# A selective scan with a two-tap convolution and a second output buffer, its 32 units spread over 8 sampling tiles instead of 12

### What is the reference?

```python
# layer 0 (inputs: 4096 pixels, channels in chunks of 32, inner width 64, 16 states)
xz = x @ in_proj_w.T
xc, z = jnp.split(xz, 2, axis=-1)
xc = silu(causal_depthwise_conv4(xc, conv_w) + conv_b)
x_dbl = xc @ x_proj_w.T
dt, Bc, Cc = jnp.split(x_dbl, [DT_RANK, DT_RANK + D_STATE], axis=-1)
dt = jax.nn.softplus(dt @ dt_proj_w.T + dt_proj_b)
# for each state: h = exp(dt * A) * h + dt * B * xc;  y = sum over states of C * h;  y = (y + D * xc) * silu(z) @ out_proj_w.T
...
# layer 1: for every pixel, 16 groups x 9 taps, four bilinear corners each
samp = v00 * (wx0 * wy0 * m00)[..., None] + v01 * (wx1 * wy0 * m01)[..., None] + v10 * (wx0 * wy1 * m10)[..., None] + v11 * (wx1 * wy1 * m11)[..., None]
out = jnp.sum(samp * mk[..., None], axis=3)
```

### What was edited?

The convolution's four taps are taken two at a time: the input stretch is loaded twice, into partitions 0 to 63 and, shifted by one pixel, into partitions 64 to 127, so that each of two products of depth 128 does two taps. The two products are issued in two portions (`conv`, `conv_rest`). `ps_c` gets two buffers; TensorE issues the B and C products of a step one step ahead, before the sum of the step before, also across the border of two units. The product `dtx` moves from the softplus to the end of the unit. The 32 units are placed before 8 sampling tiles, four each, instead of before 12 tiles, so that 24 tiles instead of 20 of each combined phase take the one-hot path.

```diff
...
 EPS = 1e-5
 D_CONV = 4
+TAP_PAIRS = D_CONV // 2
 LEFT = D_CONV - 1
 XN_ROW = LEFT + L
...
-    wx = s.sb("wx", [PAIR, P])
-    conv_row = s.sb("conv_row", [PAIR, D_CONV, P])
-    wconv = s.sb("wconv", [PAIR, D_CONV, P])
+    wx = s.sb("wx", [2 * PAIR, P])
+    conv_row = s.sb("conv_row", [2 * PAIR, TAP_PAIRS, P])
+    wconv = s.sb("wconv", [2 * PAIR, TAP_PAIRS, P])
     wz = s.sb("wz", [PAIR, P])
     wdt_in = s.sb("wdt_in", [2 * DT_RANK, P])
     wdt_out = s.sb("wdt_out", [2 * DT_RANK, P])
...
     a_exp = s.sb("a_exp", [P, STATES])
     a_neg = s.sb("a_neg", [P, STATES])
-    xnc = s.sb("xnc", [PAIR, 2, LEFT + SCAN])
+    xnc = s.sb("xnc", [2 * PAIR, 2, LEFT + SCAN])
+    one_on = slice(PAIR, 2 * PAIR)
     xc = s.sb("xc", [P, 2, SCAN])
     zs = s.sb("zs", [P, 2, SCAN])
     dt = s.sb("dt", [P, 2, SCAN])
...
     yout = s.sb("yout", [PAIR, 2, SCAN])
     ps_stage = s.ps("ps_stage", [P, SUB, BANK])
     drive = s.ps("drive", [P, 2, BANK])
-    ps_c = s.ps("ps_c", [P, SUB, BANK])
+    ps_c = s.ps("ps_c", [P, 2, BANK])
     ps_y = s.ps("ps_y", [P, SUB, BANK])
     weights_loaded = s.sem("weights_loaded")
...
                          (wdt_out, w["wdt_out"]), (wbc, w["wbc"]), (wout, w["wout"]), (pick_wide, w["pick"]),
                          (ident, w["ident"]), (col, w["col"]), (a_log, w["a_log"])):
             sp.dma_start(dst[:] if dst is not pick_wide else dst, src).then_inc(weights_loaded, 16)
-        sp.dma_start(xnc[:, 0, :], xn[bass.ds(image * C, PAIR), 0:LEFT + SCAN]).then_inc(xn_loaded[0], 16)
+        sp.dma_start(xnc[0:PAIR, 0, :], xn[bass.ds(image * C, PAIR), 0:LEFT + SCAN]).then_inc(xn_loaded[0], 16)
+        sp.dma_start(xnc[one_on, 0, 0:LEFT + SCAN - 1],
+                     xn[bass.ds(image * C, PAIR), 1:LEFT + SCAN]).then_inc(xn_loaded[0], 16)
         def unit(r, c, last_round):
             m = r * SCANS + c + 1
...
             sp.wait_ge(yout_ready, m)
             row = image * C + r * PAIR + (PAIR if c == SCANS - 1 else 0)
-            sp.dma_start(xnc[:, 1 - j, :],
+            sp.dma_start(xnc[0:PAIR, 1 - j, :],
                          xn[bass.ds(row, PAIR), nxt * SCAN:nxt * SCAN + LEFT + SCAN]).then_inc(xn_loaded[1 - j], 16)
+            sp.dma_start(xnc[one_on, 1 - j, 0:LEFT + SCAN - 1],
+                         xn[bass.ds(row, PAIR), nxt * SCAN + 1:nxt * SCAN + LEFT + SCAN]).then_inc(xn_loaded[1 - j], 16)
             sp.wait_ge(yout_ready, m + 1)
             sp.dma_start(ym[bass.ds(image * C + r * PAIR, PAIR), c * SCAN:(c + 1) * SCAN],
                          yout[:, j, :]).then_inc(stored[j], 16)
...
             sp.wait_ge(carried, STATES * (PAIRS * SCANS + 1))
             for j in range(2):
                 sp.wait_ge(stored[j], 16 * (PAIRS * SCANS // 2 + 1))
-            sp.wait_ge(xn_loaded[0], 16 * (PAIRS * SCANS // 2 + 1))
+            sp.wait_ge(xn_loaded[0], 32 * (PAIRS * SCANS // 2 + 1))
         return None, unit, end
     def stage_count(r, c):
-        return r * SCANS + c + 1, (r * (SCANS // 2) + c // 2 + 1) * 16
+        return r * SCANS + c + 1, (r * (SCANS // 2) + c // 2 + 1) * 32
     def tensor(pe):
         pe.wait_ge(weights_loaded, 16 * 11)
         nc.tensor.matmul(ps_stage[:, 0, 0:P], wdt_in[:, :], wdt_out[:, :], start=True, stop=True).then_inc(wdt_product, 1)
-        pe.wait_ge(weights_made, D_CONV + 1)
+        pe.wait_ge(weights_made, TAP_PAIRS + 1)
         pe.wait_ge(pick_made, 1)
         def conv(r, c):
             n, loaded = stage_count(r, c)
             pe.wait_ge(xn_loaded[c % 2], loaded)
             pe.wait_ge(yout_ready, n - 1 if r is not 0 or c else 1)
-            for b in range(SUB):
-                for k in range(D_CONV):
-                    last = nc.tensor.matmul(ps_stage[:, b, :], wconv[:, k, :],
-                                            xnc[:, c % 2, k + b * BANK:k + (b + 1) * BANK], start=k == 0,
-                                            stop=k == D_CONV - 1)
-            last.then_inc(conv_ready, 1)
+            nc.tensor.matmul(ps_stage[:, 0, :], wconv[:, 0, :], xnc[:, c % 2, 0:BANK], start=True, stop=False)
+
+        def conv_rest(r, c):
+            nc.tensor.matmul(ps_stage[:, 0, :], wconv[:, 1, :], xnc[:, c % 2, 2:2 + BANK], start=False,
+                             stop=True).then_inc(conv_ready, 1)
         def gate(r, c):
             n, _ = stage_count(r, c)
             pe.wait_ge(xc_ready, n)
             for b in range(SUB):
                 last = nc.tensor.matmul(ps_stage[:, b, :], wz[:, :],
-                                        xnc[:, c % 2, LEFT + b * BANK:LEFT + (b + 1) * BANK], start=True, stop=True)
+                                        xnc[0:PAIR, c % 2, LEFT + b * BANK:LEFT + (b + 1) * BANK], start=True,
+                                        stop=True)
             last.then_inc(z_ready, 1)
         def step_size(r, c):
...
                                         start=n == 0, stop=n == STATES - 1)
             last.then_inc(summed, 1)
-        for part in (conv, gate, step_size, inputs, outputs):
+        def give_input(r, c, n):
+            pe.wait_ge(scanned, (r * SCANS + c) * STATES + n + 1 + DA_SLOTS - 2)
+            spread(drive[:, n % 2, :], n, 0, c % 2).then_inc(b_ready, 1)
+
+        def give_output(r, c, n):
+            if r is not 0 or c or n:
+                pe.wait_ge(read_ready, (r * SCANS + c) * STATES + n)
+            spread(ps_c[:, n % 2, :], n, 1, c % 2).then_inc(c_ready, 1)
+
+        for part in (conv, conv_rest, gate, step_size, inputs, outputs):
             part(0, 0)
+        pe.wait_ge(mid_ready, 2)
+        pe.wait_ge(low_ready, 2)
+        give_input(0, 0, 0)
+        give_output(0, 0, 0)
         def unit(r, c, last_round):
-            pe.wait_ge(mid_ready, (r * SCANS + c + 1) * 2)
-            pe.wait_ge(low_ready, (r * SCANS + c + 1) * 2)
-            for n in range(STATES):
-                q = (r * SCANS + c) * STATES + n + 1
-                pe.wait_ge(scanned, q + DA_SLOTS - 2)
-                spread(drive[:, n % 2, :], n, 0, c % 2).then_inc(b_ready, 1)
-                pe.wait_ge(read_ready, q)
-                spread(ps_c[:, 0, :], n, 1, c % 2).then_inc(c_ready, 1)
-                if n:
-                    add_up(r, c, n - 1)
-                for at, part in ((1, conv), (3, gate), (5, step_size), (7, inputs), (11, outputs)):
+            u = r * SCANS + c + 1
+            for n in range(STATES - 1):
+                give_input(r, c, n + 1)
+                give_output(r, c, n + 1)
+                for at, part in ((0, conv), (1, conv_rest), (3, gate), (5, step_size), (7, inputs), (11, outputs)):
                     if n == at:
                         part(r, c + 1)
+                add_up(r, c, n)
+            pe.wait_ge(mid_ready, u * 2 + 1)
+            pe.wait_ge(low_ready, u * 2 + 1)
+            give_input(r, c + 1, 0)
             add_up(r, c, STATES - 1)
-            pe.wait_ge(rest_ready, (r * SCANS + c + 2) * 2)
-            pe.wait_ge(gated_ready, r * SCANS + c + 2)
+            pe.wait_ge(mid_ready, u * 2 + 2)
+            pe.wait_ge(low_ready, u * 2 + 2)
+            give_output(r, c + 1, 0)
+            pe.wait_ge(rest_ready, u * 2 + 2)
+            pe.wait_ge(gated_ready, u + 1)
             for b in range(SUB):
                 last = nc.tensor.matmul(ps_stage[0:PAIR, b, :], wout[:, :], gated[:, b * BANK:(b + 1) * BANK],
                                         start=True, stop=True)
...
         parts = (silu_x, silu_z, raw, exp_log, inputs_high, inputs_middle, outputs_high, outputs_middle)
         for part in parts:
             part(0, 0)
-        act.wait_ge(weights_made, D_CONV + 1)
+        act.wait_ge(weights_made, TAP_PAIRS + 1)
         def unit(r, c, last_round):
             act.wait_ge(dt_ready, r * SCANS + c + 1)
...
         dve.sem_inc(read_ready, 1)
         dve.sem_inc(scanned, DA_SLOTS)
         dve.wait_ge(weights_loaded, 16 * 11)
-        for k in range(D_CONV):
+        for k in range(TAP_PAIRS):
             nc.vector.tensor_tensor(wconv[:, k, :], wx[:, :], conv_row[:, k, :], ALU.mult).then_inc(weights_made, 1)
         nc.vector.tensor_copy(pick[:, :, :], pick_wide).then_inc(pick_made, 1)
         dve.wait_ge(a_made, 1)
...
             chain.link(nc.vector.tensor_tensor(log[:, :], log[:, :], lost[:, :], ALU.add))
             nc.vector.scalar_tensor_tensor(out=dt[:, c % 2, :], in0=dt_raw[:, :], scalar=0.0, in1=log[:, :],
                                            op0=ALU.max, op1=ALU.add).then_inc(dt_ready, 1)
+
+        def step_times_x(r, c):
+            n, _ = stage_count(r, c)
             dve.wait_ge(dt_ready, n)
             chain.link(nc.vector.tensor_tensor(dtx[:, c % 2, :], dt[:, c % 2, :], xc[:, c % 2, :], ALU.mult))
...
         parts = (softplus, inputs_rest, inputs_low, outputs_rest, outputs_low)
         for part in parts:
             part(0, 0)
+        step_times_x(0, 0)
         def unit(r, c, last_round):
             m = r * SCANS + c + 1
...
                 dve.wait_ge(c_ready, q)
```

(14 more changed lines are left out.)

### What does the profiler show before the change?

The page is one execution under the profiler, slowest core; times in us unless marked ns, Lnnn a source line. Parts: engine busy times, 40 slices in busy tenths (PEclk is TensorE's granted clock), DMA queues, the critical chain, the costliest instruction groups (busy, mean ns, idle before and its releaser), DMA issues. The chain is left out here.

```text
span 28712.1 us, 236999 instructions
## 1 busy us (share of the span) xinstructions
PE 17836.2 (62%) x68628; PEld 9065.6 (32%) x68628; DVE 17696.0 (62%) x26254; ACT 8411.0 (29%) x14586; POOL 16030.7 (56%) x15712
## 2 busy tenths in 40 slices
PE   4665855554774555447745554586466665688756
PEld 1221411112341111224411112243233332588633
DVE  5775377765555777655557775555576665488745
ACT  3443233331122333211223332112222222233333
POOL 0000166677776666777766667777777776155400
PEclk7777566667666666676766676666687777799988
DMA  1000111111111111112111111111111112788711
GB/s 50 4 4 23 43 26 25 27 38 38 45 42 28 27 27 27 38 37 50 38 28 27 27 26 41 37 48 39 31 29 29 29 29 53 276 300 298 242 35 28
DMA packets 1154856, 1646.29 MB, mean 57 GB/s; under 512 B 390704, under 2 KB 677992, under 8 KB 1151020
## 3 DMA queue, kind: packets, MB, share of 16 engines
q0 software_dynamic: 631296, 1081.56, 15.0%
q1 hardware_dynamic: 446636, 428.42, 5.0%
q10 hardware_dynamic: 76032, 125.86, 1.1%
HBM read 1339.59 MB, written 295.10 MB: 57 GB/s over the span
## 5 line engine op out<-in xcount | busy, mean ns | idle before, releaser
L1084 POOL DMA_INDIRECT both_sample_quads<-table,both_sample_index x11664 | 11907.7, 1021 | 5017.9 <-issue 4791.9
L1084 POOL DMA_INDIRECT last_quads<-table,last_index x2880 | 2935.4, 1019 | 902.0 <-issue 877.8
L1161 PE MATMUL both_sample_ps_dense<-both_sample_parts,both_sample_hot 128*128 128x400 bf16 x12960 | 2638.5, 343 | 248.1 <-DVE both_sample_quads L1382 248.1
L1161 PE MATMUL last_ps_dense<-last_parts,last_hot 128*128 128x400 bf16 x10368 | 2087.4, 340 | 186.1 <-DVE last_quads L1382 186.1
L505 PE MATMUL both_scan_ps_y<-both_scan_read,both_scan_ident 128*128 128x512 f32 x3072 | 2126.6, 782 | 46.3 <-DVE both_scan_read L690 46.3
L1126 PE MATMUL both_sample_ps_both<-both_sample_ident,both_sample_y 128*128 128x128 f32 x192 | 66.1, 448 | 3336.2 <-DVE both_sample_y L1315 3336.2
L2060 POOL DMA_INDIRECT deform_quads<-table,deform_index x1152 | 1156.5, 1004 | 1664.1 <-issue 1083.1
L1070 POOL MEMSET both_sample_ones<- 1x128 f32 x3 | 0.6, 195 | 3457.7 <-POOLq L57 3457.7
L683 DVE TENSOR_TENSOR_SCAN both_scan_state<-both_scan_decay,both_scan_carry,both_scan_drive 128x512 f32<-128x512 f32 x1344 | 1719.7, 1280 | 270.8 <-DVE both_scan_drive L676 219.8
L497 PE MATMUL both_scan_ps_c<-both_scan_split,both_scan_pick 96*128 96x512 bf16 x1536 | 741.2, 483 | 1792.9 <-DVE both_scan_read L690 1792.3
L2206 DVE SCALAR_TENSOR_TENSOR deform_cols<-deform_quads,deform_weight,deform_cols 128x256 f32<-128x256 f32 x3456 | 1504.7, 482 | 351.6 <-ACT deform_cols L2138 306.0
(11 more groups left out here) (495 smaller groups left out, 34530.4 us busy)
## 6 DMA issues: line engine op xcount, KB each, us to landing
both_sample_quads<-table,both_sample_index POOLq DMA_INDIRECT x11664
table<-table_quads ACTq DMA_DIRECT2D x144, 512.0 KB, 3.1
table<-both_finish_room SPq DMA_DIRECT2D x108, 512.0 KB, 2.6
last_quads<-table,last_index POOLq DMA_INDIRECT x2880
deform_win<-padded SPq DMA_DIRECT2D x128, 264.0 KB, 7.0
table_win<-padded SPq DMA_DIRECT2D x144, 195.0 KB, 2.6
padded<-repad_padded SPq DMA_DIRECT2D x4, 4675.0 KB, 14.0
table<-finish_room SPq DMA_DIRECT2D x36, 512.0 KB, 2.6
```

Source lines behind the costliest of these rows:

```text
L1084: pool.indirect_dma_start(out=smp.quads[:, j, n * size:(n + 1) * size], out_offset=None, in_=table, in_offset=bass.IndirectOffsetOnAxis(ap ...
L1161: last = nc.tensor.matmul(dense.ps[u % 2][:, 0:SPOTS * GC], dense.hot[:, k % 2, c, i * P:(i + 1) * P], dense.parts[:, c, k // TRIPLE, part ...
```

### How long did it take before?

| | before |
|---|---|
| time, median of 3 | 28742.94 us |
| profiled execution, its own time | 28713.87 us |
| span of the profile | 28712.1 us |
| TensorE (PE) busy | 17836.2 us (62%) |
| VectorE (DVE) busy | 17696.0 us (62%) |
| ScalarE (ACT) busy | 8411.0 us (29%) |
| GpSimd (POOL) busy | 16030.7 us (56%) |
| granted TensorE clock, mean | 0.729 |

### Faster or slower?

Change in run time: +0.73%.

The kernel after takes 28947.86 us (median of four executions, 28941.47 to 28955.75) against 28740.53 us for the kernel before beside it: 207 us slower, a ratio of 1.0073 with a 95% interval of 1.006 to 1.0086. The profiled execution spans 28954.0 us, 242 us more than that of before.

A forecast was written before the change was run, and what follows sets the result against it. The prediction took the scan's chain to bound the scan stage and POOL's gathers the one-hot stage. It summed 28743 + 1010 (placement) - 512 (scan's edits) = 29241, said 29220 us, range 28830 to 29480.

The forecast's parts named there:

- the term for the scan's edits: All 128 scan units: shorter VectorE waits for the drive product and the projection save 4 us a unit, -512 us.
- The price of the placement: Combined phases: moving four tiles from scan to one-hot stage costs +337 us a phase, +1010 us in three.
- The gather waits that go away with four units to a tile: Scan stage: about 75 us of gather waits, after tiles with only two units, go away in each combined phase.
- The step "VectorE never waits for `ps_c`, so the second buffer gives nothing directly": Scan units: VectorE never waits for ps_c, so its second buffer gives nothing directly.
- The step on the convolution: Unit border: eight convolution products become four in two portions; the 7.40 us wait becomes 4 to 5 us in all.
- The way to the other side: Scan units: loads land before TensorE asks, a unit saves over 8.5 us, time about 28640 us; chance of faster 0.13.

### Why the direction was right and the size was not

The forecast was 29220 us, 480 us slower; measured were 28948 us, 207 us slower. The range held the time; the size was more than twice the measured one. The step that failed is the term for the scan's edits. (A unit is 16 steps of the scan over 512 pixels; there are 128 in all. For each step TensorE makes two products that VectorE needs: the drive product, which spreads B over the partitions for the first of VectorE's three operations, and the C product, which fills `ps_c` for the last one, the read-out.)

**The main cause of the slowdown: four tiles of each of the three combined phases went from the scan stage, where GpSimd had slack, to the one-hot stage, which its gathers bound. The kernel before with this placement alone took 29692 us, 953 us more. The scan's own edits took 744 us of that back.** In the scan stage GpSimd issued 256 gathers in 400 us, in the one-hot stage 303. A moved tile takes some 36 us of sampling work off the scan's chain (with the placement alone the scan stage of the first phase shrank by 231 us, of which 88 us were waits for gathers; the rest over four tiles) and adds 139 us to the one-hot stage, although it gathers only 108 points there and not 144: in the scan stage those 144 gathers ran beside scan units that had to be done anyhow.

- *The price of the placement (+1010 us in the forecast).* Right in mechanism and nearly in size: +953 us measured. In the first combined phase the one-hot stage grew by 557 us, where I had 572 us (a tile costs 139 us, not 143), and with the placement alone the scan stage shrank by 2540 - 2309 = 231 us, where I had 235 us.
- *The gather waits that go away with four units to a tile (75 us a phase).* Right in mechanism, 13 us too small: 88 us in four waits before, none between scan units after. They tie the two halves of the change together: with 12 tiles the scan's edits gave only 621 us, in the main since the tiles with two units then waited longer for their gathers, 31 us instead of 22 us each.
- *The scan's edits (-512 us, 4 us a unit).* This term failed; measured are -744 us, and 5.6 us a unit in the first scan (65.2 to 59.6 us). Two errors of opposite sign stand in it. Without the second buffer, as the term was reckoned, the edits gave less than forecast: 29294 - 29692 = -398 us, 2.7 us a unit, with 6.0 us of drive wait and not 4 to 5. The second buffer, put at nothing, gave the rest, -346 us, and brought that wait to 3.0 us. So 114 us too much and 346 us missed left the term 232 us short; that the first took some of the second away was luck. The 4 us a unit was also at the upper end of its own terms (7.4 us less 4 to 5, plus 0.7 for the moved `dtx`, is 3.1 to 4.1), and from the whole drive wait of 8.7 us they would have given 4.4 to 5.4.
- *The step "VectorE never waits for `ps_c`, so the second buffer gives nothing directly", which put it at nothing in the sum.* Wrong, and the step by which the forecast missed. With one buffer put back into the kernel after, the time rose by 346 us, 2.7 us a unit. The trace of the kernel before showed VectorE's waits as waits for the drive product, which is true but is only the last link: TensorE works in program order, its C product waited for the read-out, and the stage product, the sum and the next drive product stood behind it. A buffer has to be judged by what its wait holds up on the engine that writes it.
- *The step on the convolution (a wait of 7.4 us that becomes 4 to 5 us, because the first portion waits for its load).* Right in mechanism, wrong in size: the wait at that step is 3.0 us. TensorE waits 4.61 us for the load and VectorE 2.96 us for the drive product behind it, and with the two portions one step later this wait vanished and 156 us went. With the old convolution put back the time rose by 353 us, 2.8 us a unit. I had priced a wait behind the second portion too; it did not come. By then the same products took half as long (1.02 us for a pair, where they had taken 1.91 us), which would explain it; no run tests that by itself.
- *The way to the other side (the waits nearly vanish and a unit saves over 8.5 us).* Not so, and the run with the later convolution tells why: with the drive wait down to 1.4 us in 1700 us, the unit of the first scan still took 58.4 us (543.3 to 2352.8 us for 31), because the scan then waited 85.0 us for ScalarE's carry, where it had waited 24.1 us.

TensorE's wait ahead of the C product in the kernel before, 1000 to 2500 us (total us, times, longest us):

```profile
PE first_ps_c L497 <- DVE first_read L690: 429.4, 280, 5.5
```

With one buffer in the kernel after it is 437.8 us in 272 waits; with two, TensorE waits ahead of the sum instead (336.2 us in 271 waits).

The old convolution and the single buffer, each put back alone, cost 353 and 346 us, which makes 699 of the 744 us if the two add up; no run has both. The rest, some 45 us, was not taken apart (the moved `dtx`, the early products across the unit border).

The Trainium skill, Perfetto Trace Analysis, section Optimization Strategy, says that consistent bubbles on the engine that should be saturated can mean that there isn't enough SBUF or PSUM for the next tile. The trace agrees: with one `ps_c` buffer VectorE waited 80 times in 1.5 ms for the drive product, 138.7 us in all, with two 25 times, 68.9 us.

The two-tap products take as long as one-tap ones at the same clock level: 2.08 us for two of depth 128 (the portion at 1019 us of the kernel after), 2.07 us for two of depth 64 (the gate at 1002 us of the run with one buffer), both at a granted clock of 0.50. The Trainium skill, TensorE: Matmul & The Clock Gate, section Back-to-back issue gap, gives the gap of a single isolated matmul by a formula in its columns alone; by that, halving the number of products at twice the depth halves their time, and the two pairs agree with it. In the unit itself 8 products took 7.19 us before and 4 took 2.08 + 1.43 us after, the last two partly at the upper level.

### What carries over to other kernels?

Before moving work between two stages, find which engine bounds each of them: work that is hidden in one stage can be the whole price in the other, and fewer instructions in total (432 gathers fewer here) say nothing. Judge a second buffer by everything that stands behind the wait in the writing engine's stream, not by whether the reader ever waits for that buffer; and ahead of a load-dependent product put work that doesn't need the load. When a wait is taken away, look for the one that was hidden just beneath it: here 3.0 us a unit of waiting went and only 1.2 us of time.

### What did the runs show of the hardware?

- The pair of fp32 products of a sum took 1.02 us at a granted clock of 1.00 (1024.5 to 1030 us of the kernel after) and 1.91 us at 0.50 (1019 to 1023 us), after TensorE had stood for 4.61 us at the unit border. The mean granted clock of the first scan (600 to 2300 us) was 0.75 before and 0.80 after, although TensorE's busy time fell from 1154 to 1122 us in that stretch. In an estimate of a TensorE-bound wait in this kernel the lower level belongs to the work right after a border (0.50 from 1018 to 1027 us before); with one `ps_c` buffer it was also granted at the gate's step (0.50 from 1002 to 1006 us).
- An indirect DMA with one index per partition (64 fp32 words fetched for each) costs GpSimd 1.3 us of its stream (303 and 305 in 400 us in the one-hot stage before and after).
- A 128 KB load issued from SyncE lands 2.8 us (median) after its issue begins, and the second load, issued 0.7 us behind it, 2.9 us after its own; TensorE stood for 4.6 us at the unit border until the second had landed.
